# First attention of a four-layer kernel: float32 probabilities in place of split halves, smaller loads, down sums on VectorE

## The chip, the cores and the metric

One Trainium2 chip, all 8 cores, each with one of the 8 sequences and no exchange between them. The metric is device microseconds of the slowest core. Each core has TensorE (PE, with its weight loads PEld), VectorE (DVE), ScalarE (ACT), GpSimd (POOL) and the load queue of SyncE (SP). TensorE runs at one of two levels, 2.4 GHz (clock 1.00 in the profile) or 1.2 GHz (0.50).

## The reference

Four residual blocks on `x` (8 x 128 x 128), with `ctx` (8 x 120 x 128) as the context of the two cross attentions:

```python
x = x + xattn0(values=ctx, keys=ctx, queries=layernorm(x))   # 16 heads of 8
x = x + moe(layernorm(x))                                    # 16 routed experts, top 4, and 2 shared
x = x + xattn1(layernorm(x), ctx, mask)                      # one head of 128
x = x + fff_attention(layernorm(x))                          # three tree-routed nets make q, k, v; then self attention

# xattn0: the same 8x8 Wq, Wk, Wv for every head
v, k, q = (einsum('nlhd,ed->nlhe', t, W) for t, W in ...)
scores = einsum('nqhd,nkhd->nhqk', q, k) / sqrt(128)
out = einsum('nhqk,nkhd->nqhd', softmax(scores), v).reshape(N, L, 128)
return out @ Wo.T + bo
```

## The kernel before

The program is written out by hand, one instruction list per engine, with semaphores between them. Each list is run in its order, so the order in the file is the order of each queue. Weights are prepared on the host and loaded whole by twelve DMAs, one from ScalarE's queue (x) and the others from SP's in this order: packa (Wq and Wk as 128 x 128 block diagonals, and ctx transposed), half (the float16 identity), packb (float32 identity, block-diagonal Wv, Wo, ctx, two columns), packc, down0, mask, up0, leafb, tree, w1, w2.

First attention. Wk and Wq are multiplied to one matrix (`FOLD`, L591), which ScalarE copies to `wqk` (L297); ctx transposed times it gives raised keys (L594). Meanwhile VectorE takes the mean and variance of x, GpSimd the reciprocal root (`rstd`, L233). Queries and keys are split into a high and a low float16 half and stored as four pieces per head (`xs4`, `ks4`: high, high, low, low against high, low, high, low), transposed by TensorE (L600, L605) and copied back (`xst`, `kst`), so that one product of 32 rows makes the score of one head. The 16 heads go in four sets p of four heads. For each p there are `scores(p)` (queries in rows, for the row maximum, VectorE L417), `scoresT(p)` (keys in rows, bank p of `SCT`), and `less_max(p)` (L644), which adds the negative maximum by a product with the identity. ScalarE then takes the exponential of 120 x 512 into `probT` (L317).

The values product has probabilities stationary, four heads per p. Each probability is split: `probh` (a float16 copy, L400, the last by ScalarE L319) and `probl` (the rest, L404 on VectorE and L258 on GpSimd). The values are split in three bfloat16 parts with a column of ones (`vparts`, 25 columns per head, L236 to L242 on GpSimd). `values(p)` (L659, L660) does two products per head. VectorE sums the three parts (`osum`, L412), takes the reciprocal of the sums (L411) and multiplies (`onorm`, L460). TensorE transposes `onorm` (L685), and `Y0` (L692) is its product with `cvoc`, which is Wv times Wo (`CVO_P`, L623) less its row means (GpSimd L261, L263). `warm(n)` (L584) are n products of zeros with 512 columns that only keep TensorE busy. `context_products()` (L620) are the key and value products of the second cross attention, read by ScalarE into kT1 and vT1 (L323); L688 and L689 use them.

Then x1 = `Y0` + `x0b` (L474), its transpose, router logits (L702), `rstd` of x1 (L225 on GpSimd), the up products of the experts (L709), gates, gelu and the down product with `downc` (L731). `downc` is the down weights less their row means: ScalarE copies nine chunks with their sums (`down_sums`, L308, six ahead of the copy of onT and three behind x1's), and VectorE subtracts the means in two pieces (`center_down`, L466, L468). GpSimd's queue between has the two bias rows less their means (`rowsc`, L245, L247), `x0b`, cvoc, then the mask of the second attention (L266, L267), and `rstd` of x1 behind these.

Of the kernel before, what the change touches and what calls it, by code (L numbers as in the profile page):

```python
# [26 lines left out]
VC = 3 * HD + 1  # L27
# [7 lines left out]
DOWN_FIRST = 6  # L35
HALF = slice(0, GROUPS // 2 * T)
# [9 lines left out]
A_WQ, A_WK, A_CT, A_END = 0, 128, 256, 376  # L46
B_ID, B_WV, B_WO, B_CTX = 0, 128, 256, 384
B_P0 = B_CTX + D
B_P1 = B_P0 + 1
B_END = B_P1 + 1  # L50
C_AQ, C_AK, C_AV, C_AO, C_ROW, C_RT, C_ND = 0, 128, 256, 384, 512, 768, 784
C_BK, C_BV, C_BQ, C_NB, C_TH, C_B1 = range(C_ND + NETS * NODES, C_ND + NETS * NODES + 6)
C_END = C_B1 + NETS * CH
# [3 lines left out]
def build(nc: bass.Bass, x, packa, half, tree, packb, packc, mask, up0, down0, w1, w2, leafb, out):  # L57
    stack = ExitStack()
    with stack:
# [3 lines left out]
        def sem(name):  # L63
# [6 lines left out]
        pa, pb, pc = sb("pa", [128, A_END]), sb("pb", [128, B_END]), sb("pc", [128, C_END])  # L70
        half_sb, tree_sb = sb("half_sb", [128, 128], F16), sb("tree_sb", [128, H_END], F16)
# [4 lines left out]
        ident, identh = pb[:, B_ID:B_ID + 128], half_sb[:, :]  # L76
        ctx_sb = pb[0:S2, B_CTX:B_CTX + D].rearrange("s (h e) -> s h e", e=HD)
# [5 lines left out]
        zero = sb("zero", [128, 1], F16)  # L83

# [3 lines left out]
        x0c = sb("x0c", [T, HEADS, 2, HD])  # L88
# [4 lines left out]
        vparts, vres = sb("vparts", [S2, HEADS, VC], BF16), sb("vres", [S2, HEADS, HD])  # L93
        probT = sb("probT", [S2, PER, GROUPS * T])
        probh, probl = sb("probh", [S2, PER, GROUPS * T], F16), sb("probl", [S2, PER, GROUPS * T], F16)
        osum = sb("osum", [T, D])
# [45 lines left out]
        s_x, s_pa, s_half, s_tree, s_pb, s_pc, s_mask = (  # L142
            sem(n + "_loaded") for n in ("x", "packa", "half", "tree", "packb", "packc", "mask"))
# [3 lines left out]
        s_const, s_zero, s_vp = sem("pool_constants"), sem("zero_ready"), sem("value_parts")  # L147
# [3 lines left out]
        s_ln0, s_r0, s_x0c, s_xh, s_xs, s_xTp, s_xst = (  # L151
            sem("ln0_step"), sem("rstd0"), sem("x_centred"), sem("x_hi"), sem("x_split"), sem("x_stack_psum"), sem("x_stack"))
# [3 lines left out]
        s_pha, s_phv, s_plv, s_plp = sem("prob_hi_act"), sem("prob_hi_dve"), sem("prob_lo_dve"), sem("prob_lo_pool")  # L156
        s_rd, s_osum, s_on, s_onp, s_onT, s_y0 = (
            sem("out_reciprocal"), sem("out_summed"), sem("out_normed"), sem("onT_psum"), sem("onT"), sem("attn0_out"))
# [30 lines left out]
        CVO_P = bank[4][:, 256:256 + D]  # L189
        CTXW, O, ONT_P, Y0, CTXP = bank[4], (bank[5], bank[5], bank[6], bank[6]), bank[6], bank[4], bank[7]  # L190
# [12 lines left out]
        @block.sync  # L203
        def _(sp):
            sp.dma_start(pa[:, :], packa).then_inc(s_pa, 16)
            sp.dma_start(half_sb[:, :], half).then_inc(s_half, 16)
            sp.dma_start(pb[:, :], packb).then_inc(s_pb, 16)
            sp.dma_start(pc[:, :], packc).then_inc(s_pc, 16)
            sp.dma_start(down0_sb[:, :, :], down0).then_inc(s_down0, 16)
            sp.dma_start(mask_sb[:, :], mask.broadcast_to([128, S2])).then_inc(s_mask, 16)  # L210
            sp.dma_start(up0_sb[:, :], up0).then_inc(s_up0, 16)
            sp.dma_start(leafb_sb[:, :, :], leafb).then_inc(s_leafb, 16)
            sp.dma_start(tree_sb[:, :], tree).then_inc(s_tree, 16)
            sp.dma_start(w1_sb[:, :], w1).then_inc(s_w1, 16)
            sp.dma_start(w2_sb[:, :, :], w2).then_inc(s_w2, 16)
            sp.wait_ge(s_out, 1)
            sp.dma_start(out, out_sb[:, :]).then_inc(s_stored, 16)
            sp.wait_ge(s_stored, 16)

        @block.gpsimd  # L220
        def _(pool):
            def rstd_of(i):
# [6 lines left out]
            pool.memset(vparts[:, :, 3 * HD:VC], 1.0).then_inc(s_vp, 1)  # L229
# [4 lines left out]

            pool.wait_ge(s_pb, 16)
            pool.tensor_copy(vparts[:, :, 0:HD], ctx_sb).then_inc(s_vp, 1)  # L236
            pool.wait_ge(s_vp, 2)
            pool.tensor_tensor(vres[:, :, :], ctx_sb, vparts[:, :, 0:HD], ALU.subtract).then_inc(s_vp, 1)
            pool.wait_ge(s_vp, 3)
            pool.tensor_copy(vparts[:, :, HD:2 * HD], vres[:, :, :]).then_inc(s_vp, 1)  # L240
            pool.wait_ge(s_vp, 4)
            pool.tensor_tensor(vparts[:, :, 2 * HD:3 * HD], vres[:, :, :], vparts[:, :, HD:2 * HD], ALU.subtract).then_inc(s_vp, 1)  # L242

            pool.wait_ge(s_rsum, 2)
            pool.tensor_scalar(rowsc[:, :, D:DM], rsum[:, :, None], 1.0 / D, None, ALU.mult).then_inc(s_rowsc, 1)  # L245
            pool.wait_ge(s_rowsc, 1)
            pool.tensor_tensor(rowsc[:, :, 0:D], rowsc[:, :, 0:D], rowsc[:, :, D:DM].broadcast_to([128, 2, D]), ALU.subtract  # L247
                               ).then_inc(s_rowsc, 1)

            pool.wait_ge(s_x0c, 1)  # L250
            pool.tensor_tensor(x0b[:, D:DM], mv[:, 0:1], rowsc[:, 0, D:DM], ALU.add).then_inc(s_x0b, 1)
            pool.wait_ge(s_rowsc, 2)
            pool.tensor_tensor(x0b[:, 0:D].rearrange("t (g e) -> t g e", e=HD), x0c[:, :, 0, :],
# [677 lines left out]
```

## Time and profile before

| what | value |
|---|---|
| median of 3 runs | 50.13 us (50.19, 49.60, 50.13) |
| the profiled execution | 49.37 us; span of its slowest core (core 4) 47.6 us |
| spans of the eight cores | 46.9, 46.6, 46.0, 46.1, 47.6, 45.9, 46.1, 46.4 us |
| busy on core 4: PE, PEld, DVE, ACT, POOL | 40.3, 29.6, 28.3, 21.6, 17.9 us |
| chain that ended last: PE, DVE, DMA, ACT | 68%, 14%, 6%, 3% of the span |
| loads, KB and us from issue to landing | packa 188 in 3.1; half 32 in 3.0; packb 257 in 4.8 (at 6.4); packc 429 in 6.7; down0 576 in 7.9; up0 576 in 8.5; mask 15 in 7.6 |
| rate of the loads between 2.4 and 8.3 us | 131 to 243 GB/s |
| ScalarE L313, one bias row with its sum | starts 0.31 us apart |
| ScalarE L299, the first copy of the keys | starts at 5.82 us; one 128 x 128 copy (L297) 0.28 us |
| ScalarE L317, one exponential | 0.59 us |
| GpSimd, mask: L266 and L267 | 0.52 and 0.29 us |
| TensorE L591, the product of Wk and Wq | starts at 3.84 us |
| TensorE L625, one float32 record with its latency | 0.268 to 0.275 us |
| first score products (L630) | at 7.66 us |

An engine's busy time is what its instructions take; PE's is modelled and includes the latency of each product, so a busy PE need not be a PE at its peak. The chain of waits is followed back from the last instruction to what released each one. A float32 product shows as two records, each with its own weight load. The profile is of the slowest core unless a row says otherwise.

### The profile page before, as it was taken

To read this page: it belongs to the slowest core of one execution; us is meant where nothing else is said; L and a number is where in the kernel's file an instruction comes from. 1 tells how busy PE (TensorE), PEld (TensorE's weight loads), DVE (VectorE), ACT (ScalarE), POOL (GpSimd) and SP (SyncE) were. 2 spreads that over 40 slices of the span, in tenths; PEclk is the share of its full clock that TensorE was granted. 3 is DMA by queue.
4 is the path that set the end of the run, shared out by engine and by line. 5 is a ranking of instruction groups with operands and counts; after the bars stand their busy time and mean duration, and the time that the engine had idled before them with its cause. 6 is when DMAs were issued, how large, how long until landed. Compare 5 with 4: busy or idle time off the path is not lost.

```text
span 47.6 us, 860 instructions; the slowest of 8 cores (45.9 to 47.6 us)
## 1 busy us (share of the span) xinstructions
PE 40.3 (85%) x297; PEld 29.6 (62%) x297; DVE 28.3 (59%) x76; ACT 21.6 (45%) x73; POOL 17.9 (38%) x36
## 2 busy tenths in 40 slices
PE   2998996699576499999999996999999999999500
PEld 1314554588224483989998333467899999998200
DVE  0005575998998862497197953506699998023020
ACT  0900232689994106898779405020387542003400
POOL 3000448089999504794000420090029954000000
PEclk9999999999999955555599999999999999999999
DMA  0398789999999999940000000000000000000001
GB/s 0 68 226 131 158 242 238 343 397 397 414 351 341 279 310 324 361 162 10 0 7 0 0 0 0 0 0 0 0 0 14 0 0 0 0 0 0 0 0 55
DMA packets 1876, 5.74 MB, mean 121 GB/s; under 512 B 464, under 2 KB 1104, under 8 KB 1616
## 3 DMA queue, kind: packets, MB, share of 16 engines
q1 hardware_dynamic: 1728, 5.63, 38.2%
q10 hardware_dynamic: 144, 0.07, 0.5%
q8 instruction: 2, 0.03, 0.2%
q14 instruction: 2, 0.02, 0.2%
HBM read 5.63 MB, written 0.07 MB: 120 GB/s over the span
## 4 chain that ended last, share of the span: by engine, by line
PE 68%; DVE 14%; DMA 6%; ACT 3%; issue 2%; DVEq 0%
PE bank L805 11%; PE bank L790 10%; PE bank L584 9%; PE bank L709 7%; DMA pa<-in_packa 6%; DVE probl L404 6%; PE bank L731 4%; PE bank L644 2%; PE bank L766 2%; PE bank L591 2%; PE bank L692 2%; PE bank L594 2%; DVE negmax L417 1%; ACT probT L317 1%; PE bank L630 1%
## 5 line engine op out<-in xcount | busy, mean ns | idle before, releaser
L584 PE MATMUL bank<-zero 128*128 128x512 f16 x32 | 12.5, 474 | 0.9 <-DVE zero L421 0.9
L225 POOL TENSOR_TENSOR rstd<-ve,minushalf 128x1 f32<-128x1 f32 x3 | 2.0, 665 | 10.3 <-DVE ve L388 10.3
L584 PEld LDWEIGHTS bank<-zero 128*128 128x128 f16 x32 | 3.8, 121 | 2.5 <-issue 1.1
L291 POOL TENSOR_TENSOR hid<-biased,taken 128x512 f32<-128x512 f32 x3 | 3.9, 1287 | 3.8 <-ACT biased L367 3.7
L790 PE MATMUL bank<-x3nT,w_sb 128*128 128x128 f32 x40 | 5.2, 281 | 0.0
L367 ACT ACTIVATE biased<-bank,pc 128x128 f32<-128x128 f32 x12 | 3.4, 370 | 3.9 <-PE bank L790 3.9
L790 PEld LDWEIGHTS bank<-x3nT,w_sb 128*128 128x128 f32 x40 | 4.7, 192 | 0.3 <-issue 0.2
L805 PE MATMUL bank<-hid,w_sb 128*128 128x128 f32 x32 | 3.7, 275 | 0.0
L805 PEld LDWEIGHTS bank<-hid,w_sb 128*128 128x128 f32 x32 | 3.7, 192 | 0.0
L560 DVE SCALAR_TENSOR_TENSOR hid<-biased,taken 128x512 f32<-128x512 f32 x3 | 3.5, 1168 | 0.1
L709 PEld LDWEIGHTS bank<-x1nT,up_sb 128*128 128x128 f32 x14 | 3.1, 316 | 0.2
L709 PE MATMUL bank<-x1nT,up_sb 128*128 128x128 f32 x14 | 3.1, 392 | 0.0
L404 DVE TENSOR_TENSOR probl<-probT,probh 120x512 f16<-120x512 f32 (+1 forms) x3 | 3.1, 1069 | 0.0
L308 ACT ACTIVATE downc<-down_sb 128x128 f32<-128x128 f32 x9 | 2.7, 328 | 0.0
L417 DVE TENSOR_REDUCE negmax<-bank 128x4 bf16<-128x480 f32 x4 | 2.4, 650 | 0.5 <-PE bank L630 0.5
L258 POOL TENSOR_TENSOR probl<-probT,probh 120x512 f16<-120x512 f32 (+1 forms) x2 | 2.4, 1228 | 0.0
L659 PEld LDWEIGHTS bank<-vparts,probl 120*128 120x128 f16 x16 | 1.0, 96 | 2.2 <-POOL probl L258 1.6
L317 ACT ACTIVATE probT<-bank 120x512 f32<-120x512 f32 x4 | 2.3, 590 | 0.1
L805 PE MATMUL bank<-w_sb,hid 128*128 128x128 f32 x16 | 2.3, 276 | 0.0
L659 PE MATMUL bank<-vparts,probl 120*128 120x25 bf16 x16 | 1.3, 176 | 1.0 <-POOL probl L258 0.6
L423 DVE BATCH_NORM_STATS2 stats<-x_sb 128x6 f32<-128x128 f32 x1 | 0.3, 294 | 3.1 <-DMA x_sb<-in_x 3.1
L508 DVE TENSOR_TENSOR gated<-gelu,bank 128x256 f32<-128x256 f32 x4 | 1.4, 417 | 1.2 <-PE bank L727 1.2
(188 smaller groups left out, 87.7 us busy)
## 6 DMA issues: line engine op xcount, KB each, us to landing
w_sb<-in_w SPq DMA_DIRECT2D x2, 1536.0 KB, 13.8
down_sb<-in_down SPq DMA_DIRECT2D x1, 576.0 KB, 7.9
up_sb<-in_up SPq DMA_DIRECT2D x1, 576.0 KB, 8.5
pc<-in_packc SPq DMA_DIRECT2D x1, 429.0 KB, 6.7
pb<-in_packb SPq DMA_DIRECT2D x1, 257.0 KB, 4.8
leafb_sb<-in_leafb SPq DMA_DIRECT2D x1, 192.0 KB, 7.9
pa<-in_packa SPq DMA_DIRECT2D x1, 188.0 KB, 3.1
tree_sb<-in_tree SPq DMA_DIRECT2D x1, 96.0 KB, 7.5
```

The source lines that it names most:

```text
L258: pool.tensor_tensor(probl[:, p, cols], probT[:, p, cols], probh[:, p, cols], ALU.subtract).then_inc(s_plp, 1)
L291: pool.tensor_tensor(hid[:, 4 * g:4 * g + 4, :], biased[:, 4 * g:4 * g + 4, :], taken_of(g), ALU.mult).then_inc(s_hp, 1)
L308: act.activation(downc[:, c, 0:D], down0_sb[:, c, :], ACT.Copy, accum_out=dsum[:, c:c + 1]).then_inc(s_dsum, 1)
L317: act.activation(probT[:, p, :], SCT[p][0:S2, :], ACT.Exp, scale=SCALE).then_inc(s_p, 1)
L367: last = act.activation(biased[:, k, :], FUP[g % 4][:, k % 4 * T:(k % 4 + 1) * T], ACT.Relu, bias=pc[:, C_B1 + k:C_B1 + k + 1])
L404: dve.tensor_tensor(probl[:, p, cols], probT[:, p, cols], probh[:, p, cols], ALU.subtract).then_inc(s_plv, 1)
L417: dve.tensor_reduce(negmax[:, p, :], SC[p][:, 0:GROUPS * S2].rearrange("t (j k) -> t j k", k=S2), AX.X, ALU.max, negate=True).then_inc(s_n ...
L560: dve.scalar_tensor_tensor(hid[:, 4 * g:4 * g + 4, :], biased[:, 4 * g:4 * g + 4, :], 0.0, taken_of(g), ALU.max, ALU.mult).then_inc(s_hv, 1)
L584: pe.matmul(where[:, :], zero[:, :].broadcast_to([128, 128]), zero[:, :].broadcast_to([128, 512]), start=True, stop=True)
L709: last = pe.matmul(UP[i][:, (c - c0) * T:(c - c0 + 1) * T], up0_sb[:, c * 128:(c + 1) * 128], src[:, :], start=True, stop=True)
L790: last = pe.matmul(FUP[g % 4][:, i * T:(i + 1) * T], w1_sb[:, c * 128:(c + 1) * 128], xnT[3][:, :], start=True, stop=True)
L805: return pe.matmul(FACC[net][:, 0:128], *((w, act) if net < 2 else (act, w)), start=start, stop=stop)
```

## The change

- Values: the float32 `probT` is the stationary operand itself, and `v9`, the context with a column of ones per head (9 columns, made on the host), the moving one, in float32. One product per head in place of two. `probh`, `probl`, `vparts`, `osum` and what computes them are gone. The reciprocal and the multiplication read the sums in PSUM, for sets 0 to 2 in one pair and set 3 in another.
- TensorE's order: values(0) stands between less_max(2) and less_max(3), values(1) to (3) behind less_max(3), `context_products` behind values(3); the warm-up products between less_max(2) and values(3) are gone (five in four places), and one of two behind the raised keys. The CVO product moves ahead of the scores, in place of a warm-up, into bank 3, and scoresT(3) waits for its copy.
- Head weights: Wk and Wq come as 8 rows of 16 repetitions each; their product over 8 rows has every head pair, and VectorE multiplies with a block mask `same_head` when it makes `wqk`. GpSimd makes this mask and the two identities at the start (memset and affine_select).
- The halves of keys and queries are written once each, and copied for the second piece (ScalarE three small operations, VectorE two).
- Down sums: one reduction of 9 x 128 columns on VectorE behind the row maxima; GpSimd takes the means and subtracts in one piece, behind x0b. ScalarE's nine sums are gone.
- GpSimd centres the bias rows one at a time, the second behind the down weights; ScalarE sums the second row behind vT1. The mask load passes up0's.

```diff
+            sp.dma_start(headw_sb[:, :], headw).then_inc(s_kw, 16)
+            sp.dma_start(ctxT_sb[:, :], ctxT).then_inc(s_ct, 16)
+            sp.dma_start(pv[:, :], packv).then_inc(s_pvl, 16)
...
+            pool.memset(same_head[:, :, :], 1.0).then_inc(s_same, 1)
+            pool.memset(identh[:, :], 0.0).then_inc(s_idh, 1)
+            pool.memset(ident[:, :], 0.0).then_inc(s_id, 1)
+            pool.wait_ge(s_same, 1)
+            pool.affine_select(same_head[:, :, :], same_head[:, :, :], [[-HD, HEADS], [0, HD]], ALU.is_ge, 0.0, base=0,
+                               channel_multiplier=1).then_inc(s_same, 1)
...
-            for p, cols in ((0, slice(0, GROUPS * T)), (2, HALF)):
-                pool.wait_ge(s_phv, p + 1)
-                pool.tensor_tensor(probl[:, p, cols], probT[:, p, cols], probh[:, p, cols], ALU.subtract).then_inc(s_plp, 1)
...
+            pool.wait_ge(s_dsum, 1)
+            pool.tensor_scalar(downc[:, :, D:DM], dsum[:, :, None], 1.0 / D, None, ALU.mult).then_inc(s_dmean, 1)
+            pool.wait_ge(s_dmean, 1)
+            pool.tensor_tensor(downc[:, :, 0:D], down0_sb[:, :, :], downc[:, :, D:DM].broadcast_to([128, CHUNKS0, D]), ALU.subtract
+                               ).then_inc(s_downc, 1)
+
+            center_row(1)
...
-            act.activation(wqk[:, :], FOLD[:, 0:D], ACT.Copy).then_inc(s_wqk, 1)
...
+            dve.wait_ge(s_same, 3)
+            dve.wait_ge(s_fold, 1)
+            dve.tensor_tensor(wqk[:, :], FOLD[:, 0:D], same_head[:, :, :].rearrange("d h e -> d (h e)"), ALU.mult).then_inc(s_wqk, 1)
...
-            for p in range(3):
-                prob_hi(p)
-            prob_lo(1)
-            prob_lo(2, slice(HALF.stop, GROUPS * T))
-            prob_lo(3)
-            sum_heads(0, 2)
-            sum_heads(2, 4)
+            dve.wait_ge(s_down0, 16)
+            dve.tensor_reduce(dsum[:, :], down0_sb[:, :, :], AX.X, ALU.add).then_inc(s_dsum, 1)
+            normed(0, PER - 1, O[0])
+            normed(PER - 1, PER, O[PER - 1])
...
+                pe.wait_ge(s_p, p + 1)
                 for j in range(GROUPS):
                     h, at = PER * j + p, (GROUPS * p + j) * VC
-                    dst = O[p][:, at:at + VC]
-                    pe.matmul(dst, probl[:, p, j * T:(j + 1) * T], vparts[:, h, :], start=True, stop=False)
-                    last = pe.matmul(dst, probh[:, p, j * T:(j + 1) * T], vparts[:, h, :], start=False, stop=True)
+                    last = pe.matmul(O[p][:, at:at + VC], probT[:, p, j * T:(j + 1) * T], v9[:, h, :], start=True, stop=True)
                 last.then_inc(s_pv, 1)
...
             less_max(2)
-            warm(1, bank[5])
+            values(0)
             less_max(3)
-            context_products()
-            warm(2, bank[7])
-            values(0)
-            warm(1, bank[7])
             values(1)
-            warm(1, bank[7])
             values(2)
             values(3)
+            context_products()
```

## Rows read from the trace of the kernel before

**Rows 1.** Spans and mean clocks of two cores.
```profile
core 2: 46.0 us, clock 0.996
...
core 4: 47.6 us, clock 0.927
```

**Rows 2.** Stretches of core 4: from:to, length, busy us (instructions) by engine, clock, DMA.
```profile
core 4: us, PE busy (x) PEld busy (x) DVE busy (x) ACT busy (x) POOL busy (x), PEclk, DMA share, GB/s
14.00:16.00 2.00, 0.71 (x16) 0.55 (x16) 1.77 (x8) 0.78 (x6) 1.74 (x4) 1.00 1.07 320
16.80:20.00 3.20, 3.20 (x13) 2.28 (x13) 1.33 (x6) 1.77 (x11) 1.30 (x3) 0.50 1.01 332
22.00:24.00 2.00, 2.00 (x13) 2.00 (x12) 0.83 (x3) 1.35 (x4) 0.00 (x0) 0.60 0.02 4
```

**Rows 3.** The same columns: core 5, then core 6.
```profile
10.25:13.50 3.25, 3.25 (x18) 2.69 (x18) 3.14 (x6) 2.53 (x6) 3.25 (x5) 0.50 0.75 219
...
16.50:19.50 3.00, 3.00 (x13) 2.05 (x12) 1.18 (x5) 1.49 (x11) 0.99 (x3) 0.50 0.99 304
```

**Rows 4.** Chain of waits of core 4: start, us, what.
```profile
6.63 0.24 PE bank L600 x4
...
11.77 2.98 DVE probl L404 x3
...
14.98 0.03 PE bank L660
...
15.20 0.21 DVE rden L411
...
15.73 0.30 DVE onorm L460
...
16.84 0.73 PE bank L692 x2
...
21.17 2.13 PE bank L709 x10
...
45.25 0.35 DVE out_sb L577
```

**Rows 5.** Chain of waits of core 2, then one piece of core 6's.
```profile
16.11 0.30 DVE onorm L460
...
43.70 0.35 DVE out_sb L577
...
16.87 0.51 PE bank L692 x2
```

**Rows 6.** Timeline of core 4, 8 to 13 us: start, us, operation, [idle before].
```profile
8.07 2.35 DVE L417 TENSOR_REDUCE negmax<-bank 128x4 bf16<-128x480 f32 x4 [0.55 <-PE bank L630]
...
10.51 0.38 PE L584 MATMUL bank<-zero 128*128 128x512 f16 x1
...
11.22 0.60 PE L625 MATMUL bank<-pa,pc 128*128 128x120 f32 x4
...
12.16 0.38 ACT L323 ACTIVATE kT<-bank,pc 128x120 f32<-128x120 f32 x1
12.40 0.38 ACT L323 ACTIVATE vT<-bank,pc 128x120 f32<-128x120 f32 x1
```

**Rows 7.** Timeline of core 2: the weight loads of L702.
```profile
18.72 0.30 PEld L702 LDWEIGHTS bank<-pc,x1cT 128*128 128x128 f32 x2 [0.54 <-ACT x1cT L334]
```

**Rows 8.** Timeline of core 4, the first 5 us.
```profile
0.92 2.74 PE L584 MATMUL bank<-zero 128*128 128x512 f16 x6 [0.92 <-DVE zero L421]
...
4.83 0.57 POOL L233 TENSOR_TENSOR rstd<-ve,minushalf 128x1 f32<-128x1 f32 x1 [3.86 <-DVE ve L427]
```

**Rows 9.** Groups by line, GpSimd: count | busy us, mean ns | idle before.
```profile
L291 POOL TENSOR_TENSOR hid<-biased,taken 128x512 f32<-128x512 f32 x3 | 3.9, 1287 | 3.8 <-ACT biased L367 3.7
...
L263 POOL TENSOR_SCALAR cvoc<-cvo,cvoc 128x128 f32<-128x128 f32 x1 | 0.9, 908 | 0.1
...
L247 POOL TENSOR_TENSOR rowsc<-rowsc 128x256 f32<-128x256 f32 x1 | 0.6, 615 | 0.1
```

More of the change, by code:

```diff
@@ L43, with build @@
 GONE = -3e38
[L46 to L50, printed above, removed]
+K_WK, K_WQ, K_END = 0, D, 2 * D
+V_WV, V_WO, V_CTX, V_END = 0, 128, 256, 256 + HEADS * (HD + 1)
 C_AQ, C_AK, C_AV, C_AO, C_ROW, C_RT, C_ND = 0, 128, 256, 384, 512, 768, 784
 C_BK, C_BV, C_BQ, C_NB, C_TH, C_B1 = range(C_ND + NETS * NODES, C_ND + NETS * NODES + 6)
-C_END = C_B1 + NETS * CH
+C_P0 = C_B1 + NETS * CH
+C_P1 = C_P0 + 1
+C_END = C_P1 + 1
 H_END = NETS * 128
-def build(nc: bass.Bass, x, packa, half, tree, packb, packc, mask, up0, down0, w1, w2, leafb, out):
+def build(nc: bass.Bass, x, headw, ctxT, packv, packc, tree, mask, up0, down0, w1, w2, leafb, out):
     stack = ExitStack()
@@ L139, in build @@
         x3full, out_sb = sb("x3full", [T, D]), sb("out_sb", [T, D])
-        s_x, s_pa, s_half, s_tree, s_pb, s_pc, s_mask = (
-            sem(n + "_loaded") for n in ("x", "packa", "half", "tree", "packb", "packc", "mask"))
+        s_x, s_kw, s_ct, s_tree, s_pvl, s_pc, s_mask = (
+            sem(n + "_loaded") for n in ("x", "headw", "ctxT", "tree", "packv", "packc", "mask"))
         s_up0, s_down0, s_w1, s_w2, s_leafb = (sem(n + "_loaded") for n in ("up0", "down0", "w1", "w2", "leafb"))
         s_stored = sem("stored")
-        s_const, s_zero, s_vp = sem("pool_constants"), sem("zero_ready"), sem("value_parts")
+        s_const, s_zero, s_same, s_idh, s_id = (
+            sem("pool_constants"), sem("zero_ready"), sem("same_head_mask"), sem("identity_half"), sem("identity"))
         s_fold, s_wqk, s_kk, s_kh, s_kl, s_kTp, s_kst = (
@@ L634, in scoresT @@
             def scoresT(p):
+                if p == PER - 1:
+                    pe.wait_ge(s_cvo, 1)
                 for j in range(GROUPS):
@@ L862, in _constants @@
             cur = 2 * cur + 1 + bit
-    return b, c, half, tree
+    return c, tree
 def _layout(a):
@@ L886, in _layout @@
     leafb[:, 0:PARTS] = b2.transpose(1, 0, 2)[:, None]
-    constb, packc, half, tree = _constants()
+    packc, tree = _constants()
     for col, m in ((C_AQ, f["L1_xattn_Wq"].T), (C_AK, f["L1_xattn_Wk"]), (C_AV, f["L1_xattn_Wv"]), (C_AO, f["L1_xattn_Wo"]),
@@ L902, in _layout @@
     for b in range(CORES):
-        packa = np.concatenate([blockw[0], blockw[1], f["ctx_1024"][b].T], axis=1)
-        packb = constb.copy()
-        packb[:, B_WV:B_WV + 128] = blockw[2][:, unit_order]
-        packb[:, B_WO:B_WO + 128] = f["L0_xattn_Wo"].T
-        packb[0:S2, B_CTX:B_P0] = f["ctx_1024"][b]
-        own = {"x": np.ascontiguousarray(f["x"][b]), "packa": np.ascontiguousarray(packa), "packb": packb,
+        packv = np.zeros((128, V_END), np.float32)
+        packv[:, V_WV:V_WV + 128] = blockwv[:, unit_order]
+        packv[:, V_WO:V_WO + 128] = f["L0_xattn_Wo"].T
+        values = np.ones((S2, HEADS, HD + 1), np.float32)
+        values[:, :, 0:HD] = f["ctx_1024"][b].reshape(S2, HEADS, HD)
+        packv[0:S2, V_CTX:V_END] = values.reshape(S2, V_END - V_CTX)
+        own = {"x": np.ascontiguousarray(f["x"][b]), "ctxT": np.ascontiguousarray(f["ctx_1024"][b].T), "packv": packv,
                "mask": np.ascontiguousarray(f["mask_BxS2_bk0"][b][None])}
@@ L911, in _layout @@
     return cores
-ORDER = ("x", "packa", "half", "tree", "packb", "packc", "mask", "up0", "down0", "w1", "w2", "leafb")
+ORDER = ("x", "headw", "ctxT", "packv", "packc", "tree", "mask", "up0", "down0", "w1", "w2", "leafb")
 def kernel(**inputs):
```

228 lines of the change are left out of this document (98 added, 130 removed).

## The prediction, made before the changed kernel was run

> **What bounds the kernel now.** I read the spans and clocks of the cores first [rows 1]. The slowest core, core 4, took 47.6 us of a 49.37 us execution, so 1.77 us lie outside its span; the median of the runs shown is 50.13, which is 0.76 above that execution. Core 2, at full clock nearly throughout, took 46.0. The stretches of core 4 show where it lost this: in 14 to 16 us TensorE was busy for 0.71 of 2 us, and then its clock stood at the lower level (0.50, that is 1.2 of 2.4 GHz) from before 16.8 to about 23.6 (0.60 over 22 to 24 is 1.6 us of low clock in it) [rows 2]. Core 5 was low from 10.25 to 13.5 instead, core 6 from 16.5 to 19.5 [rows 3]. What the long fall costs is read from two chains: from the start of `onorm` to the start of `out_sb` core 4 needs 45.25-15.73 = 29.52 us, core 2 needs 43.70-16.11 = 27.59, so 1.93 less [rows 4, 5].
>
> The chain of waits of core 4 then says what the early part waits for. It runs from the loads through TensorE to the row maxima, and stands 2.98 us on the three `probl` subtractions of VectorE: the splitting of the probabilities into two halves. From the products `Y0` on (16.84 in the chain, 16.77 with their weight load) nearly all is TensorE [rows 4]. The change works on what is ahead of `Y0`; behind it only the shift and the clock matter.
>
> **The change, part by part.** *The splitting goes.* TensorE is through with less_max(2) at about 10.5, where a warm-up starts now [rows 6]. The new order puts values(0) there, then less_max(3) and values(1) to (3). A float32 product is two records. The four records of L625 take 0.60 with a last one of 0.275 (table), so they start (0.60-0.275)/3 = 0.108 apart; the two of L702 on core 2, with only 16 moving columns, still load 0.30-0.19 = 0.11 apart [rows 6, 7]. So nine moving columns save nothing: the load of 128 stationary float32 columns sets the pace. 16 heads x 2 records x 0.108 = 3.5 us of loads. The 32 half-precision records of now start 0.03 apart, under 1 us in all [rows 4].
>
> In order: values(0) 8 x 0.108 = 0.86, to 11.36; less_max(3) 4 x 0.055 = 0.22 (an estimate from the half-length of a 0.108 record), to 11.58, with its exponential (0.6) ended at 12.4, well ahead of values(3); 24 x 0.108 = 2.59, to 14.17; with the last record's latency of 0.27 the sums stand at 14.4. Then the reciprocal 0.21, one multiply of 0.30 as `onorm` takes now, and two hand-overs of 0.05: `onorm` ends at 15.0 instead of 16.03 [rows 4]. The `osum` reduction is gone with it.
>
> *Behind it.* The context products now follow values(3): 4 records, standing at 14.8. ScalarE reads kT1 and vT1 (starts 0.24 apart [rows 6]), sums the second bias row (0.31 by the table) and only then copies onT: 14.85+0.24+0.24+0.31 = 15.65, ended 15.93. L688 and L689 fill TensorE to 15.95. `Y0` starts at 15.97 instead of 16.77: **0.8 us sooner at the upper clock**. Of the 1.0 won, 0.2 goes into ScalarE's queue, and if vT1's read were late too, all behind it (onT, aK, cB, x1's copy) would be.
>
> *Start.* `packa` (188 KB) becomes 8 KB and 60 KB, but six warm-ups hold TensorE until 0.92+2.74 = 3.66, where the first product starts at 3.84 now: at most 0.18 sooner [rows 8]. `wqk` moves from ScalarE to VectorE, behind the statistics, which end at about the same time. The copies that duplicate the halves stand as three ScalarE operations ahead of the x transposes: 5.82+3 x 0.28 = 6.65, where these start at 6.63 now [rows 4]. I take 0, with ends -0.2 and +0.4. GpSimd builds the mask and the identities ahead of `rstd`, by three memsets and four selects of 128 columns. No row shows a select. The nearest are half of L247's 0.61 for 256 columns, 0.3, and L263's 0.91 [rows 9]: 1.2 to 3.6 us from about 1.2 on, ended 2.4 to 4.8, where `rstd` starts at 4.83 now [rows 8]. So it is hidden; 0.3 more per select would cost 1.2.
>
> *Loads.* Ahead of packc 477 KB become 268; at the page's 200 GB/s packc and down0 land 1 us sooner. No wait of the chain hangs on them. The mask passes up0 and lands at about 12; it is needed at 17. packv now stands ahead of the scores in TensorE's queue by way of the CVO product; it has fewer bytes ahead than packb, landed 6.4, and the scores start at 7.66. The read of CVO ends over 1 us before scoresT(3) wants its bank. All at 0.
>
> *Down sums.* Nine sums of ScalarE and two centrings of VectorE go; they are off the chain. VectorE gets one reduction of 1152 columns: the maxima take 0.65 for 480 [rows 6], so 1.2 to 1.56 from about 10.5, under the values (these end at 14.4; uncovered it would cost the 1.4). The centring moves to GpSimd: 256 columns take 0.61, 512 take 1.29 [rows 9], so 1152 take 2.9, from 12.4 to 15.3; behind it in GpSimd's queue stand the second bias row and the mask, to about 17.9, and behind these `rstd` of x1, whose input is ready at 17.7 after the shift. 0.1 lost. Sum: -0.8+0+0.1 = **-0.7 us with the clock as it is**.
>
> **The clock.** Five warm-up products leave the stretch between the maxima and `onorm`; in it stand 32 products of nine columns. Do they keep the clock up? The trace has one hint. On core 4 TensorE was busy for 3.20 of 3.20 us from 16.8 to 20, and the clock stayed low until 23.6; core 6 passed the same work from 16.5, and its clock rose at 19.6 [rows 2, 3]. A full busy column did not bring the clock back. So I do not count on it to hold it, and take it that the clock falls on every core between 11 and 16 us, on the slowest one early in the values. At the lower level ten records of L709 take 2.13, 0.213 each, 0.105 more than at the upper [rows 4].
>
> With a fall at 12.3, 8+7 records are done and 17 remain: +1.8. The context products and L688/L689 add 0.4 each: `Y0` at 15.97+2.6 = 18.6, 1.8 later than now. Behind it the core fares as core 6 if the clock rises soon (`Y0` at 16.87 by its chain, span 46.1 by the table): 46.1+1.7 = 47.8; or as core 4: 47.6+1.8 = 49.4 [rows 1, 5]. The middle is 48.6, with 1.77 outside 50.4, and 0.5 of the 0.76 by which the median stands above the profiled execution: **50.9 us forecast**. The gain from the splitting is spent on loads at the lower clock. Falls from 11.4 to 14.2 give it a range of its own, 49.7 to 52.0.
>
> The Trainium skill ("TensorE: Matmul & The Clock Gate", LDWEIGHTS) has a load go by its stationary columns, at columns/1.2 ns: 107 ns for each of 32, 3.4 us, against 1 us if it went by the moving ones. By that rule, the trace agrees (0.11 at 16 moving columns); the other reading would make every case here 2.5 us faster.
>
> **Rivals.** *The clock holds.* For it: from 7.6 to 14.8 TensorE never waits in the new order, where it now waits three times for `probl`. Against: core 4 above. The slowest core is then one at the upper clock: 46.0-0.7+1.77 = 47.1, with 0.5 of scatter **47.6**, 5% faster. The same page (Why this matters for your kernels) asks for matmuls without idle gaps to keep the clock up; by that rule this rival comes true, and no run here shows it.
>
> *The clock falls where it falls now,* after the values. Then only the 0.7 counts: 50.13-0.7 = **49.4**.
>
> *The clock falls before values(0)*, the slower end. Core 5 did this at 10.25 in the old order [rows 3]. All 32 records at 0.213 cost 3.4, less_max(3) 0.2, the context products and L688/L689 0.8: `Y0` at 20.4, 3.5 after core 6's; 46.1+3.5+1.77+0.5 = **51.9**. It decides if the fall of the slowest core comes before 10.6 us. Against it: one core of eight did.
>
> *GpSimd becomes the bound.* At L263's rate the centring takes 0.91 x 9 = 8.2 us instead of 2.9, and ends at 20.6, the mask at 23.2, where x1's `rstd` is wanted at 20.3 in the forecast: 2.9 late, **53.8**. It decides from 5.3 us for the centring on. Against it: L263 ran beside VectorE's `probl`, and VectorE now waits or reads PSUM in that time. The Trainium skill ("SBUF — State Buffer", Who interferes with whom) lets VectorE block GpSimd only with two inputs in SBUF or in a two-port mode; the trace bears this out as far as L263 goes.
>
> **How the numbers follow.** Forecast 0.41 (0.17 of it over 51.13), clock holds 0.33, falls as now 0.13 (0.03 under 49.13), falls before the values 0.09, GpSimd 0.04. About 2% is what a measurement of this kernel can tell from no change: faster 0.36, within 0.34, slower 0.30. The cases lie on both sides; the range over them is 47.2 to 51.9. It leaves out the GpSimd case, half of the early fall, the top of the forecast and the tail of the held clock.
>
> **What would show it.** The granted clock of each core between 11 and 16 us, and the spacing of the values' records: 0.108 or 0.213. If values(p) needs more than 1 us at full clock, the loads were mis-sized. `onorm` to `Y0` near 1 us with kT1, vT1 and the bias row ahead of onT shows the 0.2 given back. VectorE's down sum must end before values(2), GpSimd's centring by 15.5. The scores later than 7.9 would mean that the start costs. If no core falls before 16 us, the forecast is wrong and the first rival right.

## The result: 54.51 us, and the profile after

| | before | after |
|---|---|---|
| median of 4 runs (lowest, highest) | 50.14 us (49.6, 50.19) | 54.51 us (54.1, 54.61) |
| ratio, 95% interval | | 1.089 (1.078 to 1.100) |
| profiled execution, its largest span | 49.37, 47.6 (core 4) | 54.54, 52.5 (core 5) |

The change makes the kernel 9% slower. The forecast was 50.9, and its range ended at 51.9. Ratios use only executions within 1.5% of the shortest of their kernel and with both halves of the chip alike; where too few are left on either side (e4 to e7 and e9) no ratio is given, and cores are compared within one execution.

The spans and mean recorded clocks of the cores after the change answer to [rows 1]:

```profile
core 0: 52.2 us, clock 1.000
core 1: 49.8 us, clock 0.851
core 2: 52.0 us, clock 1.000
...
core 4: 48.8 us, clock 0.895
core 5: 52.5 us, clock 0.989
...
core 7: 48.8 us, clock 0.895
```

There are two groups. Cores 1, 4 and 7 show a clock that fell, and end at 48.8 to 49.8. The other five, at a recorded clock of 0.99 to 1.00, are **slower** by 2 to 4 us. That can't be read from the clock alone, so I looked at what the products took. The timeline of core 5 (start, us, operation, [idle before]):

```profile
4.38 0.61 PE L563 MATMUL bank<-zero 128*128 128x512 f16 x1
...
12.39 1.82 PE L636 MATMUL bank<-pv,probT 120*128 120x9 f32 x8
...
14.52 5.24 PE L636 MATMUL bank<-pv,probT 120*128 120x9 f32 x24
...
22.50 0.64 PE L664 MATMUL bank<-cvoc,onT 128*128 128x129 f32 x2
```

and of core 4:

```profile
4.38 0.49 PE L563 MATMUL bank<-zero 128*128 128x512 f16 x1
...
10.40 1.01 PE L636 MATMUL bank<-pv,probT 120*128 120x9 f32 x8
...
11.56 5.24 PE L636 MATMUL bank<-pv,probT 120*128 120x9 f32 x24
...
15.13 0.23 DVE L400 RECIPROCAL rden<-bank 128x12 f32<-128x12 f32 x1 [3.56 <-PE bank L636]
...
19.54 0.64 PE L664 MATMUL bank<-cvoc,onT 128*128 128x129 f32 x2
```

Core 4 does its first eight float32 records in 1.01 us, (1.01-0.27)/7 = 0.106 apart: the upper clock. The next 24 take 5.24, 0.213 each: the lower. Core 5 has 0.21 in **both**. Its warm-ups, its products for the maxima and everything else up to about 26 us are spaced as at 1.2 GHz too. So on five of eight cores TensorE never rose at the start; the recorded clock reads 1.00 until its first recorded change. By span and clock (51.9 or more at 0.985 or more, as these five have), 24 of the 32 core spans of the four executions of this kernel are such misses. The stretches of the two cores (from:to, length, busy us (instructions) by engine, clock, DMA share, GB/s), first core 4, then core 5:

```profile
11.40:14.80 3.40, 3.40 (x21) 3.40 (x19) 0.17 (x1) 0.60 (x1) 2.40 (x2) 0.51 1.08 380
...
22.00:24.00 2.00, 2.00 (x17) 1.61 (x16) 1.87 (x12) 1.38 (x2) 2.00 (x6) 1.00 0.00 0
...
12.40:16.00 3.60, 3.60 (x22) 3.60 (x21) 0.21 (x1) 1.20 (x2) 2.39 (x2) 1.00 0.81 234
```

On both, TensorE is busy all the time in the values, with 21 or 22 instructions in 3.4 to 3.6 us: the same low rate, whether the clock column says 0.51 or 1.00. The chain of waits of core 5 (start, us, what), answering to [rows 4]:

```profile
8.21 0.52 PE bank L609 x8
8.75 0.67 DVE negmax L407
...
12.60 1.61 PE bank L636 x8
14.21 0.51 PE bank L625 x4
14.72 5.03 PE bank L636 x24
19.75 1.05 PE bank L604 x4
...
22.71 0.43 PE bank L664 x2
```

The 2.98 us of `probl` are gone, and 6.64 us of float32 products have come. From core 4 to core 5 there are 3.7 us of span: values(0) starts 1.99 later (12.39 against 10.40); to `Y0` another 0.97 is lost, which is eight records at 0.105 more and less_max(3); and 0.74 lies behind `Y0`. On core 4 the start stands where the forecast had it: the scores from 7.55 and the maxima from 7.95 (8.07 before). On core 5 they stand at 8.14 and 8.75; "the scores later than 7.9 would mean that the start costs" was the forecast's own sign, and it came true there. VectorE's down sum and GpSimd's centring, here on core 5, are hidden.

```profile
11.27 1.35 DVE L448 TENSOR_REDUCE dsum<-down_sb 128x9 f32<-128x1152 f32 x1
...
13.05 2.13 POOL L267 TENSOR_TENSOR downc<-down_sb,downc 128x1152 f32<-128x1152 f32 x1
```

### The profile page after: what moved, and what is told of

Same layout as the page of the kernel before. It is cut to its first block, busy times and chain, and to the rows that moved or that the text cites. A ratio compares the mean times of both kernels' runs of the same rounds, so it can differ in the third digit from the quotient of the medians.

```text
span 52.5 us, 830 instructions; the slowest of 8 cores (48.8 to 52.5 us)
## 1 busy us (share of the span) xinstructions
PE 46.8 (89%) x290; PEld 37.0 (70%) x290; DVE 23.9 (46%) x69; ACT 18.8 (36%) x55; POOL 18.0 (34%) x40
## 4 chain that ended last, share of the span: by engine, by line
PE 84%; ACT 4%; DVE 4%; issue 2%; DVEq 0%
PE bank L636 13%; PE bank L563 12%; PE bank L777 10%; PE bank L762 9%; PE bank L681 5%; PE bank L625 5%; PE bank L703 4%; PE bank L738 2%; PE bank L604 2%; PE bank L618 2%; PE bank L660 1%; PE bank L574 1%; PE bank L609 1%; PE bank L570 1%; DVE negmax L407 1%
## 5 line engine op out<-in xcount | busy, mean ns | idle before, releaser
L563 PE MATMUL bank<-zero 128*128 128x512 f16 x25 | 9.9, 490 | 1.0 <-DVE zero L411 1.0
L636 PEld LDWEIGHTS bank<-pv,probT 120*128 120x128 f32 x32 | 7.1, 333 | 0.0
L636 PE MATMUL bank<-pv,probT 120*128 120x9 f32 x32 | 7.1, 360 | 0.0
L563 PEld LDWEIGHTS bank<-zero 128*128 128x128 f16 x25 | 3.0, 124 | 2.7 <-issue 1.3
L625 PE MATMUL bank<-identh,negmax 128*120 128x128 f16 x16 | 2.7, 325 | 0.3 <-DVE negmax L407 0.3
L625 PEld LDWEIGHTS bank<-identh,negmax 128*120 128x120 bf16 x16 | 2.0, 214 | 0.7 <-DVE negmax L407 0.5
L681 PEld LDWEIGHTS bank<-x1nT,up_sb 128*128 128x128 f32 x14 | 2.4, 242 | 0.2
L681 PE MATMUL bank<-x1nT,up_sb 128*128 128x128 f32 x14 | 2.3, 316 | 0.0
```

Source lines behind the costliest of these rows:

```text
L563: pe.matmul(where[:, :], zero[:, :].broadcast_to([128, 128]), zero[:, :].broadcast_to([128, 512]), start=True, stop=True)
L625: last = pe.matmul(SCT[p][0:S2, j * T:(j + 1) * T], negmax[:, p, j:j + 1].broadcast_to([T, S2]), identh[:, :], start=False, stop=True, ski ...
L636: last = pe.matmul(O[p][:, at:at + VC], probT[:, p, j * T:(j + 1) * T], v9[:, h, :], start=True, stop=True)
L681: last = pe.matmul(UP[i][:, (c - c0) * T:(c - c0 + 1) * T], up0_sb[:, c * 128:(c + 1) * 128], src[:, :], start=True, stop=True)
```

## Experiments

Two questions: is it the float32 values, or the rest (start, loads, down sums) that costs? And is it the clock, or the products as such? The kernel before took 49.16 to 49.52 in these comparisons. The changed kernel itself was timed only in the first comparison, where the kernel before took 50.14, so a difference from its 54.51 is uncertain by some 0.6 to 1.0 us. Since the time is that of the slowest of eight cores, I read the largest span beside it; about 2 us lie outside.

### Is one part of the start to blame?

The changed kernel has one warm-up product fewer behind the raised keys, and its first product works over 8 rows instead of 128. Each was undone alone, and the first was done alone in the kernel before.

```diff
 e1:  .then_inc(s_kk, 1)
-            warm(1)
+            warm(2)
 e2:
-        headw_sb = sb("headw_sb", [HD, K_END])
+        headw_sb = sb("headw_sb", [D, K_END])   (rows 8 to 127 zero)
 e3, in the kernel before:
-            warm(2)
+            warm(1)
```

> The changed kernel with one thing undone: two warm-up products instead of one behind the raised keys. Theory A (the loss is made of two parts: TensorE misses its rise to 2.4 GHz at the start on five cores, and runs 24 values products at 0.213 us on all eight; the missed rise comes from the warm-up that was taken out): every core rises before 5 us, the transposes take 0.06 to 0.1 us each, the values still stand at 0.213, Y0 at 19.5 to 19.8 as on cores 1, 4 and 7 of the changed kernel, span 49 to 50, time 51 to 52. Rival B (the float32 loads alone make the whole loss): 54.5, the same. Rival C (the rise is missed for another cause, the product over 8 rows or the gap before the transposes): five or so cores stay low again, 54.5.

> The changed kernel with the head weights as 128 rows (120 of them zero), so that the first product works over 128 rows again; 128 KB are loaded instead of 8. Theory A (the missing warm-up makes TensorE miss its rise): no change in the clock, 54.5, or up to 0.5 more where the larger load is late. Rival C1 (the product over 8 rows is what leaves TensorE low): all cores at the upper clock from about 5 us, 51 to 52. Rival B (the values' float32 loads make the whole loss): 54.5.

> The kernel before with one warm-up product instead of two behind the raised keys, nothing else. Theory A (this warm-up carries the rise at the start): the rise at about 6.4 us is missed on several cores, scores to maxima run at half speed, time 51 to 54. Rivals B and C: 50.1, no change.

| | time | ratio (95%) | profiled: cores that miss the first rise |
|---|---|---|---|
| e1 | 54.43 | 1.111 (1.100 to 1.122) | 3 of 8, low to 24 us or more, spans 52.0 to 52.4 |
| e2 | 54.30 | 1.109 (1.097 to 1.120) | 3 of 8, likewise, spans 52.3 to 52.4; a fourth, 51.3, rose and fell again at 8.8 |
| e3 | 49.49 | 1.012 (1.001 to 1.022) | 4 of 8, up between 14.6 and 16.8 us, spans 47.3 to 47.8 |

My theory A, that the one warm-up carries the rise, falls: with it back, 14 of the 32 core spans of its four executions still show a missed rise, against 24 of the changed kernel, and one such core is enough for 54.4. The product over 8 rows is no full answer either: with 128 rows it is 7 of 32, every execution has one, and 11 more spans look like the fourth core of e2 (51.2 to 51.8 at a clock of 0.82 to 0.835). But the warm-up has a part: without it the kernel before shows 9 missed rises in 32 core spans (e3; clock of 0.985 or more, span of 47.2 or more), with it 4 in 56 in the same comparison.

E3 is the more telling miss. I expected 51 to 54 where the rise was missed; four cores did miss it, and the kernel lost 1%. Its core 5, which missed the rise, and core 6, which did not, with the warm-up ahead of the scores on each:

```profile
core 5: 47.8 us, clock 0.997
core 6: 45.4 us, clock 0.996
7.43 0.63 PE L584 MATMUL bank<-zero 128*128 128x512 f16 x1
6.55 0.38 PE L584 MATMUL bank<-zero 128*128 128x512 f16 x1
```

**With the old values a missed rise costs 0.4 to 2.4 us of span in this execution; what it costs with the float32 ones, the next run shows.**

### The float32 values alone

The kernel before, with only the values part changed:

```diff
-                    pe.matmul(dst, probl[...], vparts[:, h, :], start=True, stop=False)
-                    last = pe.matmul(dst, probh[...], vparts[:, h, :], start=False, stop=True)
+                    last = pe.matmul(dst, probT[...], vparts[:, h, :], start=True, stop=True)
```

> The kernel before with only its values part changed: float32 probabilities stationary, values and ones moving, one product per head, no splitting; start, loads and down sums stay as they were. Theory A (values at 0.213 on cores where the clock falls in them, start sound): rise at about 6.4 us as before, clock falls at 11 to 12.5 us, 17 to 24 values records at 0.213, span 48 to 49.5, time 50 to 51.5. Rival (the clock holds when the start is sound): 32 records at 0.108, span 46 to 46.6, time 47.6 to 48.5. Rival B (the float32 loads make the whole loss of 4.4 us by themselves): 54 to 55.

Four executions: 55.72, 55.58, 49.50, 55.89. The cores of the profiled one:

```profile
core 1: 47.3 us, clock 0.928
core 2: 53.9 us, clock 1.000
core 3: 46.4 us, clock 0.963
core 4: 53.9 us, clock 1.000
core 5: 46.5 us, clock 0.962
```

The timeline of core 2, which never rose, and of core 5, which rose between 4.0 and 6.0:

```profile
15.46 1.72 PE L635 MATMUL bank<-vparts,probT 120*128 120x9 f32 x8
...
19.35 3.42 PE L635 MATMUL bank<-vparts,probT 120*128 120x9 f32 x16
...
11.58 0.95 PE L635 MATMUL bank<-vparts,probT 120*128 120x9 f32 x8
...
13.63 1.85 PE L635 MATMUL bank<-vparts,probT 120*128 120x9 f32 x16
```

Same kernel, same execution, the kernel before's own start: 46.5 or 53.9 us. Three of the four executions have one or two cores at 53.7 to 54.1 (five of 32 core spans), and they are the long ones; in the fourth no span is over 47.7, and it took 49.50. So with the float32 values alone the loss is there in every execution with such a core, and absent in the one without. Neither forecast of mine for this run (50 to 51.5, or 54 to 55) was the right picture: it differs from core to core and from execution to execution, and the slowest of eight counts. On core 5 these products also kept the upper clock, with warm-ups between them (the changed kernel has none there).

### The rest alone

The changed kernel with the old split values, their order and their warm-ups. In e9 I left the down sum between `probl` and the sums of the heads; e10 mends it.

```diff
 e10 against e9, VectorE and GpSimd:
-            dve.tensor_reduce(dsum[:, :], ...)   (ahead of sum_heads)
+            dve.tensor_reduce(dsum[:, :], ...)   (behind onorm)
-            pool.tensor_tensor(downc[...], ...)  (ahead of center_row(1))
+            pool.tensor_tensor(downc[...], ...)  (behind rstd_of(1))
```

> The changed kernel with its values part taken back: split probabilities (float16 halves), values in bfloat16 parts, the old order and warm-ups from the third maxima product on; start, identities, head weights as 8 rows, loads and down sums are those of the changed kernel. Theory A2 (the float32 values are what keeps TensorE low; a missed first rise is made good by 16 us with the old values): three to five cores miss the first rise, come up at 13 to 16 us, Y0 at 16.5 to 19, time 49 to 50.5. Rival F (the start and the loads make the loss): 53 to 54.5. If the start stage is better than the old one as such, down to 48.5.

> e9_old_values with its own fault mended: the down sum stands behind onorm on VectorE (in e9 its 1.34 us lay ahead of the sums of the heads) and the centring behind rstd 1 on GpSimd. It is the changed kernel without its float32 part. Theory A3 (most of the loss is the float32 values; start and loads cost a little through the missed first rise): largest span 49.2 to 49.6, time 51.2 to 51.8. Rival F (the start and the loads make most of the loss): 52.5 to 53. If the rest of the change costs nothing: 49.5 to 50.

E9 took 53.0 and e10 50.11, ratio 1.024 (1.015 to 1.032), largest span 47.9 to 48.1. E9's expectation (49 to 50.5) was missed, and its time alone would have spoken for rival F; e10 shows that it was e9's own fault. So the rest of the change, start, loads and the down sum in its mended place, costs 0.6 to 1.2 us with the old values (by the medians and by the ratio), less than I expected. It is not for want of missed rises: 20 of e10's 32 core spans show one (clock of 0.985 or more, 47.4 or more), and its core 3, which missed it, has `Y0` at 18.57, where core 5 of the changed kernel has it at 22.50. The changed kernel stands 4.4 us above e10: the float32 values on cores that miss the rise. What e9 lost is in its timeline, core 4:

```profile
14.16 1.34 DVE L482 TENSOR_REDUCE dsum<-down_sb 128x9 f32<-128x1152 f32 x1
...
15.95 2.13 POOL L287 TENSOR_TENSOR downc<-down_sb,downc 128x1152 f32<-128x1152 f32 x1
16.28 1.94 DVE L488 TENSOR_TENSOR onorm<-osum,rden 128x128 f32<-128x128 f32 x1
```

and in e10's:

```profile
17.29 0.34 DVE L486 TENSOR_TENSOR onorm<-osum,rden 128x128 f32<-128x128 f32 x1
```

Not only the 1.34 us of the sum: `onorm`, 0.34 us of work with both inputs in SBUF, took 1.94 beside GpSimd's centring, and ended 0.14 after it. The Trainium skill ("SBUF — State Buffer", Who interferes with whom) says that a VectorE instruction with two SBUF inputs contends with a GpSimd instruction that reads SBUF; the trace agrees, with 1.6 us. The changed kernel's `onorm` reads one input from PSUM.

### The products at half precision

The changed kernel with nothing else changed than float16 for probabilities and values, one product per head. The low halves are left out, so the computation is coarser.

```diff
-        probT = sb("probT", [S2, PER, GROUPS * T])
+        probT = sb("probT", [S2, PER, GROUPS * T], F16)
+            pool.tensor_copy(v16[:, :, :], v9).then_inc(s_v16, 1)
```

> The changed kernel with float16 probabilities and float16 values, one product per head and nothing else changed; the low halves are left out, so the computation is coarser. A float16 product took about 0.025 us at the upper clock and 0.05 at the lower, a float32 head two records of 0.108 or 0.213. Theory A3 (the loss is the time of the float32 products at the lower clock, not the clock as such and not the start): the first rise is still missed on some cores, 16 products take 0.9 us instead of 6.8, Y0 at 17 to 17.6 on a core that stays low, largest span 47 to 47.8, time 49 to 49.8. Rival F (start, loads, or GpSimd's and ScalarE's queues): 52 or more.

48.15 us, 0.983 (0.976 to 0.990), 6.4 us less than the changed kernel and below the 49 to 49.8 expected. The same start missed rises here too: in 14 of 32 core spans (four executions) the core shows a clock of 1.00 and 46.2 to 46.4 us. The timeline of core 5, one of these:

```profile
12.38 0.29 PE L643 MATMUL bank<-v,probT 120*128 120x9 f16 x4
...
12.99 0.56 PE L643 MATMUL bank<-v,probT 120*128 120x9 f16 x8
...
16.91 0.64 PE L671 MATMUL bank<-cvoc,onT 128*128 128x129 f32 x2
```

`Y0` at 16.91 against 22.50: 5.6 us earlier at the same low clock. A float16 product takes 0.05 there (0.56 for eight, less a last one), where a float32 head takes 2 x 0.213. So the low clock alone is not dear. **What is dear is 6.8 us of float32 loads at the low clock**, of which the lower precision leaves 0.9.

### Holding the clock with the float32 values

More warm-up products: first in the start, then between the values.

```diff
 e5, against the changed kernel:
-            warm(1)
+            warm(3)                 (behind the raised keys)
+            warm(1, bank[7])        (ahead of less_max(0))
 e6 (n = 1), e7 (n = 2), against e5:
             less_max(3)
+            context_products()
+            warm(n, bank[7])        (the same ahead of values(2) and values(3))
             values(1)
...
             values(3)
-            context_products()
+            warm(2, bank[7])
 e12 (n = 1), e15 (n = 2), against e6 and e7:
+            warm(1)                 (ahead of the scores)
+            warm(1, bank[7])        (a second, ahead of less_max(0))
+            warm(1, bank[4])        (ahead of less_max(1))
+            warm(1, bank[4])        (ahead of values(0))
```

> The changed kernel with warm-up products in two gaps of the start: three instead of one behind the raised keys, and one ahead of the first product that takes the maxima off. Theory A2 (the first rise is missed when TensorE pauses in the start, which any of the gaps can cause; the float32 values then neither hold nor restore the clock): all eight cores rise by 5.5 us, all fall at 10 to 11.6 us, 24 or more values products at 0.213, Y0 at 19.4 to 20, largest span 49.9, time 51.8. Rival D (the rise depends on the moment at which it is granted on each core, and not on these gaps): two to five cores stay low to 24 us and more, time 54.4. Rival B (the float32 loads cost the same at any clock): 54.4 and no core better than 52 us of span.

> The kernel of e5_start_filled with the context products moved ahead of values(1), one warm-up product ahead of each of values(1), (2) and (3), and two behind values(3). Theory A2: the clock is held in the values or falls late in them; where it holds 32 products at 0.108 and 3 x 0.21 of warm-ups, Y0 at 16.6 to 17, span 46 to 46.5, time 48 to 49; where it falls halfway, Y0 at 18, time 50. Rival B (the loads cost the same at any clock, and the warm-ups only add): 55. Rival E (one warm-up per four heads is too little, the clock falls at 11.3 as without): Y0 at 20.8, time 53.

> As e6_start_one_warm_each, with two warm-up products ahead of each of values(1), (2) and (3): 3 x 0.21 = 0.64 us more of TensorE's time at the upper clock. Theory A2: the clock holds on all cores, 32 products at 0.108, Y0 at 17.2 to 17.6, time 48.6 to 49.6. If one warm-up each holds it too, this one is 0.6 us slower than e6; if it does not, this one is faster. Rival B: 56.

> e6_start_one_warm_each with four more warm-up products: one behind the transposes, a second ahead of less_max(0), one ahead of less_max(1), one ahead of values(0). They cost 0.4 to 0.6 us at the upper clock where TensorE has no gap there. Theory A3 (the slow cores of e6, spans 50.3, are those whose clock falls at 10 to 11.4 us, in the scores and maxima): the fall is gone, all cores at 45.5 to 47.8, time 48 to 49.8. Rival G (TensorE is full at that place and the warm-ups only lengthen it, with the fall as before): largest span 50.8, time 52.9.

> e12_filled_densely with two warm-up products instead of one ahead of each of values(1), (2) and (3). In e12 the clock still fell at 13.1 to 14.8 us on seven cores, which took 24 or fewer of the 32 records at 0.213. Theory A3 (what is lost beyond the warm-ups' own time is the clock): where the clock holds on all cores the 32 records take 0.108, the slowest are those that rise late (e12's core 7, 47.0) plus 3 x 0.21, largest span 47.7, time 49.6. Rival G (the clock falls in the values at 14 us whatever stands between them): largest span 49.6, time 51.6.

| | time (lowest, highest) | largest span | values |
|---|---|---|---|
| e5 | 52.78 (52.71, 54.68) | 50.7 to 52.6 | of 8 profiled cores 2 never rise, 4 rise at about 9 to 10; 2 of the 6 risen ones hold the clock through all values |
| e6 | 52.41 (49.48, 52.43) | 47.5 to 50.4 | held to 15 us or later on all 8 profiled cores; spans of 50.4 in the other executions |
| e7 | 54.11 (53.96, 54.20) | 52.0 to 52.2 | 4 of 8 fall between 11.1 and 12.5, low to 22.0 or later |
| e12 | 50.96 (50.93, 51.01) | 49.0 | 7 of 8 fall between 13.9 and 15.6 |
| e15 | 49.93 (49.92, 49.98) | 47.9 to 48.0 | held on all 8; no span over 48.0 in any execution |

The rows that decide: the timeline of core 7 of e7,

```profile
12.42 1.06 PE L563 MATMUL bank<-zero 128*128 128x512 f16 x2
13.27 1.72 PE L636 MATMUL bank<-pv,probT 120*128 120x9 f32 x8
14.84 1.01 PE L563 MATMUL bank<-zero 128*128 128x512 f16 x2
15.64 1.72 PE L636 MATMUL bank<-pv,probT 120*128 120x9 f32 x8
```

and that of core 0 of e15:

```profile
14.52 0.95 PE L637 MATMUL bank<-pv,probT 120*128 120x9 f32 x8
15.33 0.59 PE L563 MATMUL bank<-zero 128*128 128x512 f16 x2
15.77 0.95 PE L637 MATMUL bank<-pv,probT 120*128 120x9 f32 x8
16.57 0.59 PE L563 MATMUL bank<-zero 128*128 128x512 f16 x2
```

E5's expectation (all rise by 5.5, all fall at 10 to 11.6) was wrong on both counts. Two of its cores held the upper clock through all 32 records with no warm-up between them, and ended at 46.8 and 46.4; on core 0, which rose at about 9.3:

```profile
12.50 2.80 PE L636 MATMUL bank<-pv,probT 120*128 120x9 f32 x24
```

So the float32 products do not always bring the clock down. Which of the risen cores fell (11.8 to 13.6 us), and when, no run explains. E6 came to the 48 to 50 expected in one execution of four. E7's expectation (held on all cores) was wrong: a core that has fallen by the context products stays down, and each warm-up then costs 0.43 us instead of 0.21; three more of them make 1.3 of the 1.7 us between the medians of e7 and e6. E12 removed that early fall, as expected of it, but met another at 13.9 to 15.6, and its 50.96 lies above the 49.8 expected. Only with both fillings (e15) does the clock hold everywhere. Then the changed kernel, fillings included, takes 1.5% more than the kernel before, 1.015 (1.010 to 1.020), and not 9%. The largest span, 47.9, is that of cores that rise as late as about 10 us; core 5, up at 4.2, ends at 46.0. What the float32 values can give on a core that rises early stands in e6: its cores 3 and 5 rose by 4.2 and held, `Y0` stood at 16.3 and 16.1, and they ended at 45.0 and 44.9.

The Trainium skill ("TensorE: Matmul & The Clock Gate", Why this matters for your kernels) asks for matmuls without idle gaps to keep the clock up. The trace does not agree for these products: core 4 of the changed kernel had no gap from 11.4 to 14.8 and stood at 0.51.

### Filling the start without float32 values

```diff
 e13: the kernel before, e14: e11_half_single, both with
-            warm(n)
+            warm(3)                 (behind the raised keys; n = 2 and 1)
+            warm(1, bank[7])        (ahead of less_max(0))
 e16, against e14:
+            warm(1, bank[7])        (a second, ahead of less_max(0))
+            warm(1, bank[4])        (ahead of values(0))
+            warm(2, bank[7])        (behind the context products)
```

> The kernel before with the same two fillings of the start as e5_start_filled (three warm-up products instead of two behind the raised keys, one ahead of less_max(0)), the old values. Theory A3 (the slowest cores of the kernel before, spans 47.5 to 48.1 at a recorded clock near 1.0, are those that miss the first rise): its largest span falls to 46.8, time 48.6 to 49. Rival D (the rise depends on its moment alone): 49.5, no change, or 0.2 more.

> e11_half_single (float16 probabilities and values, one product, the low halves left out) with the two fillings of the start of e5_start_filled. In e11 the largest span, 46.4, was that of cores that never rose before 18 us. Theory A3: fewer cores miss the rise for good, those that do rise late by 10 us: largest span 45.3 to 46, time 47.1 to 47.8; a core that misses it for good still shows 46.6, time 48.4. Rival D (fillings at the start do nothing): 48.2 to 48.4.

> e14_half_filled with two warm-up products ahead of less_max(0) instead of one, one ahead of values(0), and two behind the context products in the gap ahead of onorm. Theory A3: the clock is held or restored through the values on more cores, Y0 at 15 or before 16 at the latest, largest span 45.5, time 47.3. Rival G (the warm-ups lie on the path of a core that is low, 0.43 us each): 48.5 or more.

E13: 49.21, 0.993 (0.985 to 1.002), no difference. The missed rise was there before (17 of 216 core spans of the 27 executions up to this comparison: clock of 0.985 or more, span of 47.2 or more) and is gone with the filling (0 of 80), but cores whose clock falls later, at 47.5 and 0.914 to 0.964, are as slow, so the 48.6 to 49 expected was missed. E14: 47.20, **0.958 (0.948 to 0.969)**; none of its 40 core spans is over 45.5. E16: 46.95, **0.943 (0.932 to 0.953)**. These two beat both kernels, at the price of the coarser product.

## Why the prediction was wrong

**Right: what the products cost, and the fall on the cores that rose.** The float32 load sets the pace, 0.106 and 0.213 per record, where I had 0.108 and 0.213. On cores 1, 4 and 7 the clock falls in or ahead of the last 24 records and does not come back by TensorE being busy; the gain of the splitting is spent on loads at the lower clock. `onorm` lost its 2.98 us of `probl`, and on e6's two cores at the upper clock `Y0` stood at 16.1 to 16.3, where I had 15.97 without any added warm-ups.

**Nearly right, and in part by luck: the forecast's own core.** I had the fall at 12.3, `Y0` at 18.6 and a span of 48.6. Core 4 fell at about 11.5, so 24 instead of 17 records took 0.213: 0.7 more. `Y0` stood at 19.5, 0.9 late, and the span was 48.8 all the same, since behind `Y0` it took 29.3 us where my middle of two cases had 30.0. The spans of cores 4 and 7 are the forecast's; it missed because they are not the slowest.

**Wrong, and the cause of the 3.6 us: the start, "I take 0, with ends -0.2 and +0.4".** I costed the start in operations and never in clock. These operations came out as said: the x transposes at 6.66 (I had 6.65), selects of 0.3 to 0.4, `rstd` in time. But five cores missed the rise which every core of the profile before had. With it went 1.99 us ahead of values(0), 0.97 up to `Y0` and 0.74 behind, 3.7 in all. (Core 4 ended 0.2 above the forecast's span and 2.0 us instead of 1.77 lay outside, but the 0.5 added for scatter did not come.) The rival "the clock falls before values(0)" was this case in part: it had all 32 records at 0.213 and `Y0` at 20.4, but a start at full clock; found were `Y0` at 22.50 and a time of 54.5 instead of 51.9. I gave it 0.09 ("Against it: one core of eight did"), and overlooked that the slowest of eight counts: a case that takes one core in eight is no rare case for the kernel. And a missed rise had become dear: in e3, with the old values, cores that missed it ended at 47.3 to 47.8 and the others at 45.4 to 46.9; in e4, with the float32 ones and the same way of starting, the two that stayed low beyond 24 us ended at 53.9, one that rose at about 16 at 50.7, and the others at 46.4 to 49.6. E4 took 55.6 to 55.9 in three of four executions with the start of the kernel before, so the term was missing for the float32 values themselves and not only for the changed start.

**Wrong in size:** GpSimd's centring, 2.13 instead of 2.9. The loads' part, which I took as 0, was not tested by itself. The rival "the clock holds" (47.6) came true on no core. "GpSimd becomes the bound" was wrong on the changed kernel. The 0.2 us given back in ScalarE's queue can't be told apart at the lower clock, where core 4 needs 2.3 us from the end of `onorm` to `Y0`.

**Open:** which part of the changed start makes the miss more frequent: 24 of 32 core spans in the changed kernel, 20 in e10 and 14 in e11, which start alike, against 17 of 216 in the kernel before. Each of the two parts that were undone lowers the count (14 of 32 with the warm-up back, 7 of 32 with 128 rows) and neither removes it; the loads and the ScalarE copies ahead of the transposes were not tried. Open too is why, up to the first warm-up behind the first product, cores 4 and 5 run the same products at the same times and only one rises.

## What to carry to other kernels

A kernel on eight cores takes as long as its unluckiest core. Where the clock of TensorE may or may not rise at the start, price each stage at both levels, and count a miss on one core in eight as the ordinary case. Many narrow float32 products are poor content for such a stage: they save a splitting on VectorE (3 us here), but take 3.5 us at the upper clock and 6.8 at the lower. By themselves they never restored the upper clock here, and held it on two cores of e5 only. If the stage can be had at half precision, with the coarser result that this brings, its share becomes small at either level, and then a few warm-up products in the gaps of the start are worth their place.

## Seen of the hardware, and not expected

- The recorded clock of a core reads 1.00 until its first recorded change, though the core may never have risen: core 5 did eight records in 1.82 us at a recorded 1.00, core 4 in 1.01. The spacing of equal products tells the level.
- Whether a core rises at 4 to 5 us, at 9 to 10 or not before 24 differs between the cores of one execution (e5) and between executions of one kernel: e4 took 49.50 once and 55.6 to 55.9 three times.
- Warm-up products can harm: on a core that had fallen they took 0.43 us each instead of 0.21 and did not raise it (e7; core 7 low from 11.5 to 25.2).
- A VectorE multiply of 0.34 us took 1.94 beside a GpSimd operation of 2.13.
